# Eight-core Mamba-2 layer in fp32: row loads joined, output weights asked for in the steps, own rows of x first, two products later

**Profiler page.** One profiled execution on the slowest core, in us unless ns is written; L12 is line 12 of the kernel. 1 busy time (PEld: TensorE's weight loads), 2 busy tenths in 40 slices (PEclk: granted clock), 3 DMA queues, 4 the chain that ended last, 5 costly groups with the idle time before them and its releaser, 6 DMA issues.

```text
span 251.9 us, 4082 instructions; the slowest of 8 cores (242.0 to 251.9 us)
## 1 busy us (share of the span) xinstructions
PE 228.5 (91%) x1490; PEld 192.5 (76%) x1490; DVE 145.3 (58%) x364; ACT 100.8 (40%) x193; POOL 79.4 (32%) x101
## 2 busy tenths in 40 slices
PE   0689998997899299999999999989999999999993
PEld 0579998996797197869799696959696886966441
DVE  1469787736866124635629674485569944637232
ACT  2343567251343006373693126122632363273220
POOL 7103202144645502441000107309427072461400
PEclk9999999999999959999999999999999999999999
DMA  2899799999902999999781748988769570404401
GB/s 74 237 314 328 248 236 366 337 329 341 336 30 82 330 323 336 340 325 350 248 338 23 315 168 295 259 291 278 269 237 336 194 306 3 167 0 167 170 9 44
DMA packets 11409, 59.05 MB, mean 234 GB/s; under 512 B 3090, under 2 KB 3602, under 8 KB 4598
## 3 DMA queue, kind: packets, MB, share of 16 engines
q1 hardware_dynamic: 11272, 58.51, 68.5%
q10 hardware_dynamic: 110, 0.20, 0.3%
HBM read 57.73 MB, written 0.66 MB: 232 GB/s over the span
## 4 chain that ended last, share of the span: by engine, by line
PE 70%; DMA 17%; SPq 6%; DVE 4%; issue 1%; ACT 1%; DVEq 0%
PE bank L163 25%; PE bank L1096 21%; PE bank L982 17%; DMA neg_parts<-nparts 8%; SPq L433 4%; DMA g_raw<-in_w_gate 4%; DMA w_raw<-in_w_bc 3%; DMA zn<-in_x_win 2%; DVE acc L185 2%; PE bank L1067 1%; PE bank L1155 1%; SPq L429 1%; PE bank L1082 1%; PE bank L1060 1%; ACT acc L173 1%
## 5 line engine op out<-in xcount | busy, mean ns | idle before, releaser
L185 DVE SCALAR_TENSOR_TENSOR acc<-bank,params,acc 128x128 f32<-128x128 f32 (+1 forms) x240 | 87.3, 369 | 57.6 <-ACT acc L173 51.9
L163 PE MATMUL bank<-xt,w_raw 128*128 128x131 f32 (+1 forms) x640 | 95.1, 295 | 1.9 <-DMA w_raw<-in_w_bc 1.0
L163 PEld LDWEIGHTS bank<-xt,w_raw 128*128 128x128 f32 x640 | 87.5, 193 | 9.1 <-issue 5.7
L173 ACT ACTIVATE acc<-bank,params 128x128 f32<-128x128 f32 (+1 forms) x80 | 37.7, 472 | 102.3 <-PE bank L163 102.0
L982 PE MATMUL bank<-xt,g_raw 128*128 128x128 f32 x512 | 69.5, 280 | 6.0 <-DMA g_raw<-in_w_gate 6.0
L982 PEld LDWEIGHTS bank<-xt,g_raw 128*128 128x128 f32 x512 | 64.8, 196 | 6.5 <-DMA g_raw<-in_w_gate 6.4
L1096 PE MATMUL bank<-o_raw,zn 128*128 128x512 f32 x128 | 58.1, 598 | 0.0
L528 POOL TENSOR_TENSOR z_t<-hs,sg 128x512 f32<-128x512 f32 x14 | 17.7, 1267 | 89.4 <-issue 65.2
L1096 PEld LDWEIGHTS bank<-o_raw,zn 128*128 128x128 f32 x128 | 23.2, 190 | 23.4 <-issue 23.4
L520 POOL TENSOR_TENSOR sg<-sg,coef 128x512 f32<-128x512 f32 x14 | 17.8, 1270 | 32.7 <-ACT sg L587 24.0
L875 DVE TENSOR_REDUCE s<-sq 128x128 f32<-128x512 f32 x16 | 16.5, 1044 | 4.9 <-POOL sq L538 4.9
(11 more groups left out here) (165 smaller groups left out, 142.4 us busy)
## 6 DMA issues: line engine op xcount, KB each, us to landing
g_raw<-in_w_gate SPq DMA_DIRECT2D x16, 1024.0 KB, 11.2
w_raw<-in_w_hs SPq DMA_DIRECT2D x16, 1024.0 KB, 9.4
o_raw<-in_w SPq DMA_DIRECT2D x16, 1024.0 KB, 7.0
w_raw<-in_w_bc SPq DMA_DIRECT2D x4, 1024.0 KB, 13.6
g_raw<-in_w_base SPq DMA_DIRECT2D x1, 1024.0 KB, 4.9
exp_l<-neg_parts SPq DMA_DIRECT2D x32, 0.8 KB
wra_s<-in_w_ra SPq DMA_DIRECT2D x1, 272.0 KB, 10.8
zn<-in_x_win SPq DMA_DIRECT2D x1, 256.0 KB, 4.4
```

The costliest lines, as they stand in the source:

```text
L163: mm = pe.matmul(to, s.w_raw[n % NW][:, k, jj * P:(jj + 1) * P], s.xt[:, k, WIN - width:WIN], start=(k == 0), stop=(k == KD - 1))
L173: act.activation(s.acc[:, t % NACC, 0:n], slot(s, t)[:, KC - 1:KC - 1 + n], ACT.Identity, bias=s.taps[:, t, KC:NTAP], scale=s.taps[:, t, K ...
L185: dve.scalar_tensor_tensor(out=a, in0=slot(s, t)[:, k:k + n], scalar=s.taps[:, t, k:k + 1], in1=a, op0=ALU.mult, op1=ALU.add).then_inc(s.c ...
```

**Timings so far.**

| | before |
|---|---|
| time, median of 3 runs | 253.69 us |
| time of the profiled execution | 253.62 us |
| span of the slowest core (5) in it | 251.9 us |
| spans of the 8 cores in it | 242.0 to 251.9 us |
| TensorE busy, matmuls | 228.5 us, 91% |
| VectorE, ScalarE, GpSimd busy | 145.3, 100.8, 79.4 us |
| moved by DMA | 59.05 MB, mean 234 GB/s |

**Reference program.**

```python
xn = layernorm(x)
gate, hBC, dt = split(xn @ in_proj_w.T)         # 8192, 8192 + 2*8*128, 128 columns
hBC = silu(causal_conv4(hBC) + conv_b)
hs, B, C = split(hBC)
dt = softplus(dt + dt_bias)
A_cs = cumsum(-exp(A_log) * dt)                 # in chunks of 128 tokens
y = scan(hs * dt, A_cs, B, C) + D * hs          # within a chunk, and from chunk to chunk
xg = y * silu(gate)
xg = xg * rsqrt(mean(xg^2 per group of 1024) + eps) * norm_weight
s = xg @ out_proj_w.T                           # 8192 -> 512
g = silu(xn @ W_base.T + b_base + lora(xn))     # top 2 of 8 experts, rank 16
out = x + s * g
```

**Patch.** The readback of the exponents' rows is joined over the four blocks of heads: ten loads move what forty did. The first three loads of output weights move from ahead of the loop into steps 0, 1 and 2. Both loads of x are issued by SyncE, the core's own 128 rows first; the rows ahead of them were issued by ScalarE. On TensorE, `b_times_c(1)` and the second `spread_steps` come one tile later in step 1, and `turn_y(W1)` comes behind the output product of step 9.

```diff
@@ sync
-                sp.dma_start(xs[X_ROWS[1], 1, :], x_win[OWN0:WIN]).then_inc(x_in[1], 16)
+                for i in (1, 0):
+                    sp.dma_start(xs[X_ROWS[i], i, :], x_win[ROWS_AT[i]:ROWS_AT[i] + X_ROWS[i].stop]).then_inc(x_in[i], 16)
...
                 sp.dma_start(s.pos_parts, parts[:]).then_inc(parts_out, 16)
-                for n in range(NO):
-                    load_out(n)
                 load_item(7)
...
                     if q + NG <= NQ:
                         load_gate(q + NG)
+                    if q < NO:
+                        load_out(q)
...
                     if q == 1:
+                        h0 = PAIR_HEADS * WP
+                        pos = s.pos_parts[h0:h0 + PAIR_HEADS].rearrange("h a t -> a h t")
+                        neg = s.neg_parts[h0:h0 + PAIR_HEADS].rearrange("(n h) a t -> h a n t", h=BLOCK)
                         sp.wait_ge(parts_out, 32)
                         sp.wait_ge(picked, WBLK)
-                        for n in range(WBLK):
-                            h0 = PAIR_HEADS * WP + n * BLOCK
-                            for part in range(2):
-                                r0 = MASK_ROWS + part * HALF_ROWS
-                                src = s.pos_parts[h0:h0 + BLOCK, NPART * part:NPART * (part + 1)]
-                                sp.dma_start(exp_r[r0:r0 + NPART, n], src.rearrange("h a t -> a h t")).then_inc(rows_in, 16)
-                                for h in range(BLOCK):
-                                    r1 = r0 + NPART * (1 + h)
-                                    src = s.neg_parts[h0 + h, NPART * part:NPART * (part + 1)]
-                                    sp.dma_start(exp_l[r1:r1 + NPART, n], src).then_inc(rows_in, 16)
+                        for part in range(2):
+                            mine = slice(NPART * part, NPART * (part + 1))
+                            r0 = MASK_ROWS + part * HALF_ROWS
+                            sp.dma_start(exp_r[r0:r0 + NPART].rearrange("r n h t -> r (n h) t"), pos[mine]).then_inc(rows_in, 16)
+                            for h in range(BLOCK):
+                                r1 = r0 + NPART * (1 + h)
+                                sp.dma_start(exp_l[r1:r1 + NPART], neg[h, mine]).then_inc(rows_in, 16)
@@ scalar
-                act.dma_start(xs[X_ROWS[0], 0, :], x_win[0:OWN0]).then_inc(x_in[0], 16)
@@ tensor
-                    pe.wait_ge(rows_in, 16 * WBLK * 2 * (1 + BLOCK))
+                    pe.wait_ge(rows_in, 16 * 2 * (1 + BLOCK))
...
-                        if q == 1 and j == 0:
+                        if q == 1 and j == 1:
                             b_times_c(1)
-                        if q == 1 and j == 2:
+                        if q == 1 and j == 3:
                             pe.wait_ge(g_copied, 4)
                             spread_steps(COEF1[:], [m for m in range(NP) if m != WP][3:7])
...
-                        if q == W0 + 3 and j == 3:
-                            turn_y(W1)
...
                         output(q - LAG)
+                    if q == W0 + 3:
+                        turn_y(W1)
```

**After the run.** Faster: a run takes 4.2% less time than it did.

| | before | after |
|---|---|---|
| time, median | 253.65 us | 242.52 us |
| lowest and highest after | | 241.97 to 243.13 us |
| ratio after to before | | 0.958, 95% interval 0.954 to 0.962 |
| spans of the 8 cores, profiled execution | 242.0 to 251.9 us | 237.3 to 240.3 us |
| time of the profiled execution | 253.62 us | 241.97 us |

The kernel is 11.1 us faster. The medians are over six executions each.

What follows compares the result with a forecast made beforehand. The prediction took TensorE, starved through SyncE's queue, to bound the slowest core. It summed 8 us (gate-weight waits) + 2.5 us (later products) - 0.4 us (x), some 10 us off 253.7 us: 243.7 us, range 241.0 to 248.5 us.

Steps and rivals of the forecast that it cites:

- joint price of 8 us: Slowest core: waits for gate weights go, by fewer SyncE issues and 3 MB less ahead of the store; about 8 of 9 us.
- What bounded the kernel: TensorE in the slowest core starves through SyncE's queue; pauses and low clock together worth some 9 us.
- the step that failed: SyncE's queue: ten issues replace forty small loads; three 1 MB loads leaving ahead of the store also shorten SyncE's wait.
- The size of the joined issues: On SyncE, ten issues of about 0.4 us each, near 4 us in place of 15.5 us.
- The two products: On TensorE, later products remove the 1.7 and 1.2 us waits in every core, some 2.5 us together.
- two loads of x on one queue: The second load of x stands behind the first on one queue; charged 0.4 us.
- The rival: Odd cores starve for bandwidth, not issue; spread output weights bring the gap back elsewhere; only two short waits go, 251 us.

**Why the prediction was right or wrong.**

The time was forecast at 243.7 us, 241.0 to 248.5, and came to 242.5 us. The bottleneck was named rightly, and the weight of its two causes was not: that the total came out so close is in part luck, as their joint price of 8 us did not depend on which of them carried it.

**What bounded the kernel: right.** The forecast said that TensorE in the slower cores starved for gate weights held up in SyncE's queue, and that this cost about 9 us, the difference between core 5 and core 0. After the change that difference is 1.7 us, and no core waits for gate weights. The price of a wait is more than its length: behind the 4.93 us wait a piece that takes 0.89 us took 2.07 us. The granted clock was 0.50 from 88 to 94 us, the lower of the two levels, 1.2 GHz in place of 2.4 GHz; TensorE had stood idle from 83.6 to 88.5 us. The Trainium skill, page "TensorE: Matmul & The Clock Gate", section "Part 1: The HAM clock gate", says that an idle array falls back to 1.2 GHz and has to be busy for a while before it gets 2.4 GHz again. The trace agrees: the clock fell in that idle time and was 1.00 again from 95 us, with TensorE at work.

**What removed it: the step that failed.** The forecast put the drop from forty issues to ten first ("near 4 us in place of 15.5 us") and named the output weights as a help beside it, without a price of their own. The main cause of the measured 11.1 us is that the first three loads of output weights, 3 MB, no longer stand in SyncE's queue ahead of the loop: with them in steps 0, 1 and 2 and nothing else changed, the kernel took 246.1 us in place of 253.8 us, 7.7 us less, and no core waited for gate weights. With the rows joined and nothing else, it took 250.6 us, 3.2 us less, and six of eight cores waited 1.4 to 4.6 us for them. Those were waits at 65 to 69 us, which the kernel before has in four cores (0.8 to 3.3 us) and to which the forecast gave no cause.

Those 3 MB did two things. They stood in the queue ahead of the store of the negated parts, which took 19.9 us from issue to landing in the mean of the cores and takes 12.1 us without them. SyncE waits for that store before the small loads, and every later weight load waits behind SyncE. So the small loads began at about 61 us instead of 54, and the next weights were asked for as late as 77 to 79 us in the odd cores, which ran dry near 86 us; the even cores, at 72 to 75 us, did not. And gate weights for the third item stood behind 3 MB that no product needs before step 3. With the three loads moved only behind the store, the mean core gained 3.3 us and no core waited near 86 us any more, but two waited at 66 us, 2.2 and 0.6 us. The Trainium skill, page "DMA: Bandwidth & Descriptors", section "Queues, rings and completion order", says that an engine's ring is consumed in order; the trace agrees with the store of 192 KB that takes 8 us less without 3 MB ahead of it. At the 324 to 344 GB/s that the DMA engines moved from 62 to 86 us after the change, 3 MB take some 9 us, an estimate.

**The size of the joined issues: wrong too.** In the whole change the ten issues take 7.2 to 11.4 us, against 13.0 to 15.4 us for the forty; with the rows joined alone they took 3.9 to 5.6 us. The forecast carried over 0.4 us an issue from the old kernel and reckoned without the other part of the same change. Busy DMA engines are not enough to explain it: at 62.8 to 64.4 us of the kernel before they were 0.86 busy, and four small issues took 1.6 us; with the rows joined alone they were 0.94 busy, and four of 3 KB took 1.9 us. What differs is how much was asked for between the store and the small loads: five loads of 1 MB in the whole change, three in those two kernels. Forty loads of 0.8 KB behind the same five, with the output weights alone in the steps, took 13.8 to 16.5 us, hardly longer than before. So neither the five loads nor busy engines alone slow an issue, and the cause stays open. With forty loads put back into the whole change, the one execution at full clock in all cores took 244.0 us against 242.0 to 243.1 us, so joining adds about 1 us.

**The two products: right, as far as the runs show.** The forecast gave 2.5 us for the waits of 1.7 and 1.2 us. With the products moved alone the kernel took 252.2 us, 1.6 us less, since cores that meet late gate weights wait there instead. The forecast had no such exchange in its sum. In the whole change the waits are gone; from the 246.1 us with the output weights alone to 242.5 us there are 3.6 us, which leaves room for the full 2.9 us and joining's share. No run takes the products alone out of the whole change.

**x: too small to show.** The forecast charged 0.4 us for two loads of x on one queue. The wait for the normalised x became shorter, 7.2 to 8.0 us where it was 7.8 to 8.6, and the wait for the first weights took it back: with this part alone the kernel took 253.6 us beside 253.8 us, ratio 0.996 to 1.004. That interval of 1 us either way holds the 0.4 us charged, and zero.

**The rival did not come.** It said that the odd cores starve for bandwidth, so that output weights in the steps would compete with urgent weights and bring the gap back, 251 us. With the output weights moved alone, the odd cores' mean span is 242.7 us and the even ones' 242.8 us, where it was 249.9 and 245.1 us. The bytes are the same either way; asked for later, they stand behind what is needed first.

The parts do not add up (7.7 + 3.2 + 1.6 + 0.3 is 12.8 us, the whole is 11.1 us), and what overlaps is the wait near 86 us, which joining the rows and moving the output weights each end alone.

**What to carry to other kernels.**

In a queue that one engine fills in program order, look at what stands ahead of a small transfer on whose landing that engine will wait: here 3 MB ahead of a 192 KB store, and of gate weights, cost more than thirty surplus issues (7.7 us against 3.2 us, each mended alone). Ask for bulk data in the order in which it is first used, not as early as a buffer is free. And when one change holds two cures for the same stall, do each alone before crediting either; the plausible one from the chain of waits was worth less than half of the other.

**What the runs showed of the hardware.**

The time that SyncE spends on issuing a small load is not fixed. Loads of 0.8 KB took 0.30 us in even cores and 0.37 us in odd ones (forty took 13.0 to 13.5 us against 15.2 to 15.4 us in the kernel before). Loads of 3 KB, four in a row, took 1.89 and 1.50 us in all in core 1 with the rows joined alone (the DMA engines 0.94 and 0.72 busy), and 1.68 and 6.37 us in core 4 of the whole change (0.90 and 0.97 busy). What makes the last four so long stays open.

The odd cores carried most of the loss in the kernel before: over 144 spans granted at least 0.97 of the clock, their mean was 249.9 us and that of the even cores 245.1 us. With the rows joined alone it was 245.0 and 245.7 us, and with the output weights in the steps 242.7 and 242.8 us.
